# A GRU layer on one core: the order of the block sums on GpSimd, and of two matmul blocks on TensorE

## The chip, the core and the metric

The kernel runs on one core of one Trainium2 chip. Its time is that of the device, in microseconds, the median of several runs; everything is in fp32. A core has five engines with a queue of instructions each: TensorE (PE, with its weight loads PEld), VectorE (DVE), ScalarE (ACT), GpSimd (POOL) and SyncE (SP, here only DMAs). They meet through semaphores: an instruction waits until a count is reached, and everything behind it in the same queue waits with it.

## The reference

`x` is 16 sequences of 512 steps with 512 channels. A GRU runs over the steps and its projected state is added to `x`:

```python
Xz = einsum('btc,hc->tbh', X, Wxz) + bxz     # Xr, Xh likewise
def step(H, xs):
    xz, xr, xh = xs
    Z = sigmoid(xz + H @ Whz.T + bhz)
    R = sigmoid(xr + H @ Whr.T + bhr)
    H_tilda = tanh(xh + R * H @ Whh.T + bhh)
    H_new = Z * H + (1.0 - Z) * H_tilda
    return H_new, H_new @ Whq.T + bhq
x = x + transpose(Ys)
```

The steps depend on each other, so each has a chain: R matmuls, R gate, reset state, H matmuls, tanh, new state. The products of `x` with the three Wx don't depend on the state and fill the gaps.

## The kernel before

A **turn** is eight steps (`s8` = 0 to 7 below called step 0 to step 7); there are 64 turns, of which 60 run in loops. `t` = 8n is the first step of turn n, and a half (four steps) has the number 2n or 2n + 1.

**Each step on TensorE** (`steps`): `recur(R)`, `recur(Z)`, one block of the output product, `recur(H)`, and then a gap with products of x (`x_gap`) and of the output, ahead of the next step's `recur(R)`. `recur` has 32 matmuls of 128 columns, which wait in three parts for the three parts of the state (R) or of the reset state (H).

**Each step on VectorE** (`turn`): transposes of R (from PSUM); three reset multiplies (L1207, both inputs in SBUF), each behind its R gate; the transpose of Z; in steps 0 and 4 `z22_first` and `z22_second`; "kept" (L1234, gate Z times state); transposes of H; four scans (L1156), which give the new state. Ahead of that, in steps 0 and 4, come `state_sums`, four sums whose last increments `ys4_ready`. **On ScalarE** go the gates and copies between PSUM banks: `d_to_c` in step 1, `a_to_b` and `z21_second` in step 5, `put_u` and `put_v`, which bring the finished x products to the gates' banks.

**The x products** are made for eight steps at a time (a batch, k) by a two-level Winograd form of block matrix multiplication: seven products, each of seven blocks of 96 columns, in the banks a, b, c and d. Names such as 1A, 4A, 6D mean product 1, 4, 6, of which the first three blocks (`FIRST`) are summed in bank a and the last four (`SECOND`) in bank d. Between products, banks are copied or read out:

- `z22_first(k)` (L1129) reads bank a into `z_of` and frees it for 4A; `z22_second(k)` (L1143) reads bank d and frees it for 4D. `z12_first`, `z12_second` do the same from bank c.
- 4A is issued in the gap of step 0 (`batch_goes_on(0)`), 4D in the gap of step 4 (`batch_ends`); 6D in the gap of step 0 and 1A in that of step 4 (`batch_begins(0)`) stand beside them.

**GpSimd** makes the sums. `x_sum` and `x_sub_sum` (four each) sum the input; `combine_11`, `combine_21` and `combine_x2` (seven each a batch, called 11(1) to 11(7) and so on, all L318) turn `z_of` into the x parts that `put_u` and `put_v` read. 11 and 21 have 96 columns each, x2 has 192. Each chain is serial: op m waits for op m - 1. Their order and times are written out by hand in GpSimd's `turn`: `after_state(t + s)` waits for the state ahead of step s, `after_reset(t + s)` for the last reset multiply of step s, `after_kept(t + s)` for its "kept", and `after_sums(2n)` for `state_sums` (`ys4_ready`), which run just ahead of the R transposes of step 0, `after_sums(2n + 1)` for those of step 4. So an op stands in a place between certain ops of VectorE.

In the kernel before, the sums of batch n - 1 begin in turn n and go on in turn n + 1 (there as n - 2): x2(6) is behind reset in step 7, x2(7) behind reset in step 0 of the next turn. `z22_first` and `z12_first` of the next batch, which overwrite places that x2(6) read, wait for six x2 sums, `z22_second` for seven.

Of the kernel before, what the change touches and what calls it, by code (L numbers as in the profile page):

```python
# [34 lines left out]
def gru(nc, x_t, x_res, h0, w_x, w_h, w_q, b_gate, b_out, out):  # L35
# [6 lines left out]
    with ExitStack() as ctx:  # L42
# [227 lines left out]
        def _(pool):  # L270
# [125 lines left out]
            def turn(n, ends=True, begins=True):  # L396
                static = isinstance(n, int)
                first, second = static and n == 0, static and n == 1
                ends = ends and not first
                before = not static or n >= 2  # L400
                t = 8 * n

                if first:
                    after_reset(t)
                    w_t3(2)
                    after_state(t + 1)
                    w_t3(3)
                    output_biases()
                    after_reset(t + 1)
                    w_sub3(V0)  # L410
                elif second:
                    after_sums(2 * n)
                    w_sub3(T1)
                    after_state(t + 1)
                    w_sub3(T4)
                elif before:
                    after_sums(2 * n)
                    combine_21(4, n - 2)
                    after_reset(t)
                    combine_x2(7, n - 2)  # L420
                    after_kept(t)
                    combine_21(5, n - 2)
                    after_state(t + 1)
                    combine_21(6, n - 2)
                    combine_21(7, n - 2)
                if ends:
                    after_state(t + 1)
                    combine_11(1, n - 1)
                if begins:
                    after_state(t + 2)  # L430
                    x_sum(1, n)
                    x_sum(2, n)
                if ends:
                    after_reset(t + 2)
                    combine_11(2, n - 1)
                    after_kept(t + 2)
                    combine_11(3, n - 1)
                if begins:
                    after_state(t + 3)
                    x_sum(4, n)  # L440
                    x_sum(3, n)
                if first:
                    after_reset(t + 3)
                    w_sub3(V1)
                    after_sums(2 * n + 1)
                    w_sub3(U1)
                    after_reset(t + 4)
                    w_sub3(T3)
                if ends:
                    after_reset(t + 3)  # L450
                    combine_11(4, n - 1)
                    after_kept(t + 3)
                    combine_11(5, n - 1)
                    after_sums(2 * n + 1)
                    combine_11(6, n - 1)
                    after_reset(t + 4)
                    combine_x2(1, n - 1)
                    after_kept(t + 4)
                    combine_11(7, n - 1)
                if begins:  # L460
                    after_state(t + 5)
                    x_sub_sum(1, n)
                if ends:
                    after_state(t + 5)
                    combine_x2(2, n - 1)
                    after_reset(t + 5)
                    combine_x2(3, n - 1)
                    after_kept(t + 5)
                    combine_21(1, n - 1)
                if begins:  # L470
                    after_state(t + 6)
                    x_sub_sum(2, n)
                if ends:
                    after_state(t + 6)
                    combine_x2(4, n - 1)
                    after_reset(t + 6)
                    combine_x2(5, n - 1)
                    after_kept(t + 6)
                    combine_21(2, n - 1)
                if begins:  # L480
                    after_state(t + 7)
                    x_sub_sum(4, n)
                    x_sub_sum(3, n)
                if first:
                    after_reset(t + 7)
                    w_sub3(T2)
                if ends:
                    after_reset(t + 7)
                    combine_x2(6, n - 1)
                    after_kept(t + 7)  # L490
                    combine_21(3, n - 1)

            nc.gpsimd.memset(zeros[:], 0.0).then_inc(zeros_ready, 1)
            nc.gpsimd.memset(ones[:], 1.0).then_inc(ones_ready, 1)
# [18 lines left out]
        def _(pe):  # L513
# [226 lines left out]
            def batch_goes_on(c, k):  # L740

                if c == 0:
                    pe.wait_ge(b_put_d, k)
                    x_products(d_bank, 6, SECOND, (0, 1))
                    pe.wait_ge(w_sub3_made, 5)
                    x_products(d_bank, 6, SECOND, (2, 3)).then_inc(p6d_done, 1)
                    pe.wait_ge(z22a_out, k)
                    x_products(a_bank, 4, FIRST).then_inc(p4a_done, 1)
                elif c == 1:
                    x_products(b_bank, 2, SECOND).then_inc(p2d_done, 1)  # L750
                    pe.wait_ge(c_put_d, k)
                    x_products(d_bank, 7, SECOND, (0,))
                elif c == 2:
                    x_products(d_bank, 7, SECOND, (1, 2, 3)).then_inc(p7d_done, 1)
                    x_products(c_bank, 3, SECOND, (0,))
                else:
                    x_products(c_bank, 3, SECOND, (1, 2, 3)).then_inc(p3d_done, 1)
                    pe.wait_ge(b_started_d, k)
                    x_products(b_bank, 5, SECOND, (0, 1))
                    pe.wait_ge(w_sub3_made, 6)  # L760
                    x_products(b_bank, 5, SECOND, (2, 3)).then_inc(p5d_done, 1)
# [41 lines left out]
            with nc.body("four_steps", valid_engines=[PE]):  # L803
                def now():
                    return (pe.snap(halves, min_val=1, max_val=2 * turns),
                            pe.snap(steps_done, min_val=4, max_val=8 * turns))

                def within(c):

                    if c == 1:  # L810
                        batch_now.append(pe.snap(batch, min_val=1, max_val=turns))
                        here.append(pe.mark_branch_hint_location())
                    elif c == 2:
                        pe.reg_add(halves, halves, 1)
                    elif c == 3:
                        pe.reg_add(steps_done, steps_done, 4)

                def batch_gap(c):
                    k = batch_now[0]
                    with pe.If_ne(begins, 0):  # L820
                        batch_begins(c, k)
                        if c == 0:
                            with pe.If_ne(batch, 1):
                                batch_ends(k - 1)
                        if c == 3:
                            pe.reg_mov(begins, 0)
                    with pe.Else():
                        batch_goes_on(c, k)
                        if c == 3:
                            pe.reg_mov(begins, 1)  # L830
                            pe.reg_add(batch, batch, 1)

                here, batch_now = [], []
                steps(now, batch_gap, within)
                back = pe.br_lt(steps_done, 8 * turns - 12, on_true="four_steps", on_false="last_steps")
                back.branch_hint(here[0])
# [212 lines left out]
        def _(dve):  # L1049
# [67 lines left out]

            n_first, n_second = 3 * BLOCK, 4 * BLOCK

            def read_x2(k, sums):  # L1120

                if not isinstance(k, int) or k > 0:
                    dve.wait_ge(made_x2, 7 * k - 7 + sums)

            def z22_first(k):
                dve.wait_ge(p7a_done, k + 1)
                dve.wait_ge(p5a_out, k + 1)
                read_x2(k, 6)
                nc.vector.tensor_tensor(z_place(3, 0, 3), a_bank[:, 0:n_first], p5_first[:], ALU.add  # L1129
                                        ).then_inc(z22a_out, 1)  # L1130

            def z12_first(k):
                dve.wait_ge(p3a_done, k + 1)
                dve.wait_ge(p5a_out, k + 1)
                read_x2(k, 6)
                nc.vector.tensor_tensor(z_place(1, 0, 3), c_bank[:, 0:n_first], p5_first[:], ALU.add
                                        ).then_inc(z12a_out, 1)

            def z22_second(k):
                dve.wait_ge(p7d_done, k + 1)  # L1140
                dve.wait_ge(p5d_out, k + 1)
                read_x2(k, 7)
                nc.vector.tensor_tensor(z_place(3, 3, 7), d_bank[:, 0:n_second], p5_second[:], ALU.add  # L1143
                                        ).then_inc(z22d_out, 1)

# [176 lines left out]
```

## Time and profile before

| | |
|---|---|
| median of 3 runs | 2110.22 us (2110.0 to 2113.01) |
| the profiled execution | 2110.0 us, of which the span from first to last instruction is 2108.2 us |
| TensorE busy | 2084.8 us (99%) |
| VectorE, ScalarE, GpSimd busy | 1568.6 (74%), 1226.9 (58%), 885.1 us (42%) |
| granted TensorE clock | full speed in all 40 slices of the span |
| DMA | 58.39 MB, mean 28 GB/s |

TensorE is the fullest engine from the first slices to the last but one. The 1.8 us between the time and the span lie around the first and last instruction. Busy time of TensorE counts matmuls whose ends are modelled, so short waits between them can be hidden in it.

### The profile page before, as it was taken

How to read it: one execution, taken by the hardware profiler on the slowest of the kernel's cores; microseconds unless marked ns; L12 is line 12 of the kernel's file. 1: busy time of each engine (PE TensorE's matmuls, PEld its weight loads, DVE VectorE, ACT ScalarE, POOL GpSimd, SP SyncE). 2: the span in 40 equal slices, each digit the busy share in tenths (PEclk: the TensorE clock that was granted, in tenths of full speed). 3: DMA queues.
4: the chain of work that ended last, by engine and by line, in shares of the span. 5: the costliest groups of instructions: out<-in, count | busy, mean ns of one | idle time of the engine just before them, and what ended most of it. 6: DMA issues, size and time to landing. Idle time of an engine off the chain costs nothing.

```text
span 2108.2 us, 204973 instructions
## 1 busy us (share of the span) xinstructions
PE 2084.8 (99%) x88464; PEld 2069.1 (98%) x88464; DVE 1568.6 (74%) x9106; ACT 1226.9 (58%) x5994; POOL 885.1 (42%) x1830
## 2 busy tenths in 40 slices
PE   9899999999999999999999999999999999999997
PEld 7899999999999999999999999999999999999997
DVE  4777777777777777777777777777777777777776
ACT  2465566565556556665655565565656565655654
POOL 3344444444444444444444444444444444444431
PEclk9999999999999999999999999999999999999999
DMA  4010100000000101000000001000000000010000
GB/s 162 18 29 19 27 25 22 27 25 22 27 25 20 30 17 27 26 21 27 25 22 27 25 20 30 18 27 27 20 27 25 22 27 25 20 30 20 25 23 24
DMA packets 84285, 58.39 MB, mean 28 GB/s; under 512 B 9490, under 2 KB 75410, under 8 KB 83474
## 3 DMA queue, kind: packets, MB, share of 16 engines
q1 hardware_dynamic: 84240, 57.81, 9.2%
q8 instruction: 28, 0.46, 0.1%
q14 instruction: 13, 0.11, 0.0%
q10 hardware_dynamic: 4, 0.02, 0.0%
HBM read 41.01 MB, written 16.78 MB: 27 GB/s over the span
## 4 chain that ended last, share of the span: by engine, by line
PE 98%; DMA 1%; DVE 1%; issue 1%; ACT 0%; SPq 0%; DVEq 0%
PE u_bank L628 42%; PE v_bank L628 21%; PE y_bank L559 9%; PE d_bank L527 8%; PE b_bank L527 7%; PE a_bank L527 6%; PE c_bank L527 3%; DMA w_all<-in_w_x 0%; PE u_bank L544 0%; PE b_bank L544 0%; PE a_bank L544 0%; DVE pre_t L1052 0%; DVE scanned L1156 0%; PE c_bank L544 0%; DMA out<-y_io 0%
## 5 line engine op out<-in xcount | busy, mean ns | idle before, releaser
L1052 DVE STREAM_TRANSPOSE pre_t<-u_bank 128x32 f32<-128x32 f32 (+1 forms) x3072 | 455.6, 199 | 186.8 <-PE u_bank L628 144.7
L628 PE MATMUL u_bank<-wh,scanned 128*16 128x128 f32 (+1 forms) x16384 | 542.4, 273 | 11.0 <-DVE scanned L1156 7.4
L318 POOL TENSOR_TENSOR x_parts<-z_of 128x96 f32<-128x96 f32 x744 | 338.4, 458 | 506.3 <-DVE h_sums L1072 237.2
L628 PE MATMUL u_bank<-wh,reset_state 128*16 128x128 f32 (+1 forms) x16384 | 542.4, 273 | 2.5 <-DVE reset_state L1207 2.5
L628 PE MATMUL v_bank<-wh,scanned 128*16 128x128 f32 (+1 forms) x16384 | 542.2, 273 | 2.2 <-issue 2.2
L628 PEld LDWEIGHTS v_bank<-wh,scanned 128*16 128x16 f32 (+1 forms) x16384 | 455.0, 104 | 3.0 <-issue 2.9
L628 PEld LDWEIGHTS u_bank<-wh,scanned 128*16 128x16 f32 (+1 forms) x16384 | 428.0, 103 | 15.1 <-DVE scanned L1156 7.6
L628 PEld LDWEIGHTS u_bank<-wh,reset_state 128*16 128x16 f32 (+1 forms) x16384 | 428.0, 104 | 3.3 <-issue 2.3
L1040 ACT ACTIVATE scan_on<-pre_t 128x16 f32<-128x16 f32 (+1 forms) x1536 | 238.2, 219 | 296.0 <-DVE pre_t L1052 296.0
L318 POOL TENSOR_TENSOR z_of<-z_of 128x96 f32<-128x96 f32 x558 | 255.3, 457 | 261.7 <-DVE scan_on L1234 136.1
L1014 ACT ACTIVATE r_gate<-pre_t 128x16 f32<-128x16 f32 (+1 forms) x1536 | 234.8, 215 | 174.9 <-DVE pre_t L1052 167.4
L1156 DVE TENSOR_TENSOR_SCAN scanned<-scan_by,scan_on 128x32 f32<-128x32 f32 x2048 | 300.9, 209 | 28.6
L1234 DVE TENSOR_TENSOR scan_on<-z_gate,scanned 128x64 f32<-128x64 f32 x512 | 116.7, 228 | 187.6 <-ACT z_gate L1033 178.2
L1207 DVE TENSOR_TENSOR reset_state<-r_gate,scanned 128x16 f32<-128x16 f32 (+1 forms) x1536 | 223.0, 182 | 35.6 <-ACT r_gate L1014 8.0
L1032 ACT ACTIVATE scan_by<-pre_t 128x64 f32<-128x64 f32 x512 | 136.1, 266 | 128.8 <-DVE pre_t L1052 111.8
L527 PE MATMUL d_bank<-w_sub,x_sub 128*32 128x96 f32 x5952 | 179.7, 246 | 0.0
L1052 DVE STREAM_TRANSPOSE pre_t<-v_bank 128x128 f32<-128x128 f32 x512 | 162.2, 317 | 2.2 <-PE v_bank L628 2.2
L559 PE MATMUL y_bank<-wq_sums,h_sums 128*32 128x64 f32 x6144 | 157.0, 219 | 1.4 <-issue 1.4
L527 PEld LDWEIGHTS d_bank<-w_sub,x_sub 128*32 128x32 f32 x5952 | 140.8, 110 | 0.1
L559 PEld LDWEIGHTS y_bank<-wq_sums,h_sums 128*32 128x32 f32 x6144 | 132.2, 110 | 1.7 <-issue 1.6
L527 PE MATMUL a_bank<-w_all,x_all 128*32 128x96 f32 x3968 | 127.6, 246 | 0.0
L1033 ACT ACTIVATE z_gate<-pre_t 128x64 f32<-128x64 f32 x512 | 122.8, 240 | 0.0
(141 smaller groups left out, 2810.6 us busy)
## 6 DMA issues: line engine op xcount, KB each, us to landing
y_io<-in_x_res SPq DMA_DIRECT2D x256, 64.0 KB, 2.0
out<-y_io SPq DMA_DIRECT2D x256, 64.0 KB, 1.6
x_all<-in_x_t SPq DMA_DIRECT2D x62, 256.0 KB, 2.6
w_all<-in_w_x SPq DMA_DIRECT2D x2, 1536.0 KB, 7.8
wh<-in_w_hr SPq DMA_DIRECT2D x1, 1024.0 KB, 11.1
wh<-in_w_hz SPq DMA_DIRECT2D x1, 1024.0 KB, 14.5
wh<-in_w_hh SPq DMA_DIRECT2D x1, 1024.0 KB, 16.5
wq<-in_w_q SPq DMA_DIRECT2D x1, 1024.0 KB, 6.3
```

What stands on the lines that cost most here:

```text
L318: nc.gpsimd.tensor_tensor(*of, ALU.add).then_inc(made, 1)
L527: mm = nc.tensor.matmul(to[Q * j:Q * (j + 1), BLOCK * at:BLOCK * (at + 1)], of, by[:, j, :], start=False, stop=True, skip_group_check=True)
L559: mm = nc.tensor.matmul(y_bank[Q * j:Q * (j + 1), at:at + YW], of(m), w(m, j), start=False, stop=(m == half - 1), skip_group_check=True)
L628: mm = nc.tensor.matmul(gate_rows(g, par, slice(Q * j, Q * j + rows)), of, wh[g][:, m, P * j:P * (j + 1)], start=False, stop=(m == G - 1), ...
L1014: nc.scalar.activation(r_gate[:, a:b], pre_t[R][:, a:b, mine], ACT.Sigmoid).then_inc(r_ready[h], 1)
L1032: nc.scalar.activation(z_not, pre_t[Z][:, :, mine], ACT.Sigmoid, scale=-1.0)
L1033: nc.scalar.activation(z_gate[:], pre_t[Z][:, :, mine], ACT.Sigmoid).then_inc(z_ready, 1)
L1040: nc.scalar.activation(cand[:, a:b], pre_t[H][:, a:b, mine], ACT.Tanh).then_inc(cand_ready[h], 1)
L1052: nc.vector.transpose(flat(pre_t[g][:, a:b]), gate_part(g, par, a, b)).then_inc(done, 1)
L1156: mm = nc.vector.tensor_tensor_scan(scanned[:, par, m, (1 + s) * B:(2 + s) * B, :].rearrange("p b k -> p (b k)"), scan_by[:, m].rearrange( ...
L1207: nc.vector.tensor_tensor(reset_state[:, a:b, B:2 * B], r_gate[:, a:b], old[:, a:b], ALU.mult).then_inc(reset_ready[h], 1)
L1234: nc.vector.tensor_tensor(kept, z_gate[:], old, ALU.mult).then_inc(kept_ready, 1)
```

## The change

Three things. On GpSimd the sums stand in another order: x2(6) moves from the end of a turn to after_sums in the next one, with x2(7) right behind it and no anchor between; the other sums are shifted against their anchors. On VectorE `z22_first` and `z12_first` wait for all seven x2 sums in place of six, and `z22_second` no longer waits for them. On TensorE 4A goes ahead of 6D in the gap of step 0, and 4D (`batch_ends`) ahead of 1A in that of step 4.

```diff
                 elif before:
                     after_sums(2 * n)
+                    combine_x2(6, n - 2)
+                    combine_x2(7, n - 2)
+                    after_reset(t)
+                    combine_21(3, n - 2)
+                    after_kept(t)
                     combine_21(4, n - 2)
-                    after_reset(t)
-                    combine_x2(7, n - 2)
-                    after_kept(t)
+                    after_state(t + 1)
                     combine_21(5, n - 2)
-                    after_state(t + 1)
                     combine_21(6, n - 2)
+                    after_reset(t + 1)
                     combine_21(7, n - 2)
                 if ends:
-                    after_state(t + 1)
+                    after_kept(t + 1)
                     combine_11(1, n - 1)
                 if begins:
                     after_state(t + 2)
                     x_sum(1, n)
+                    after_reset(t + 2)
                     x_sum(2, n)
-                if ends:
-                    after_reset(t + 2)
-                    combine_11(2, n - 1)
-                    after_kept(t + 2)
-                    combine_11(3, n - 1)
-                if begins:
                     after_state(t + 3)
                     x_sum(4, n)
                     x_sum(3, n)
...
                 if ends:
                     after_reset(t + 3)
+                    combine_11(2, n - 1)
+                    after_kept(t + 3)
+                    combine_11(3, n - 1)
+                    after_sums(2 * n + 1)
                     combine_11(4, n - 1)
-                    after_kept(t + 3)
                     combine_11(5, n - 1)
-                    after_sums(2 * n + 1)
+                    after_reset(t + 4)
                     combine_11(6, n - 1)
-                    after_reset(t + 4)
-                    combine_x2(1, n - 1)
                     after_kept(t + 4)
                     combine_11(7, n - 1)
...
                 if ends:
                     after_state(t + 5)
+                    combine_x2(1, n - 1)
+                    after_reset(t + 5)
                     combine_x2(2, n - 1)
-                    after_reset(t + 5)
-                    combine_x2(3, n - 1)
-                    after_kept(t + 5)
-                    combine_21(1, n - 1)
...
                 if ends:
                     after_state(t + 6)
+                    combine_x2(3, n - 1)
+                    after_reset(t + 6)
                     combine_x2(4, n - 1)
-                    after_reset(t + 6)
-                    combine_x2(5, n - 1)
                     after_kept(t + 6)
-                    combine_21(2, n - 1)
+                    combine_21(1, n - 1)
...
                 if ends:
                     after_reset(t + 7)
-                    combine_x2(6, n - 1)
+                    combine_x2(5, n - 1)
                     after_kept(t + 7)
-                    combine_21(3, n - 1)
+                    combine_21(2, n - 1)
...
             def batch_goes_on(c, k):
                 if c == 0:
+                    pe.wait_ge(z22a_out, k)
+                    x_products(a_bank, 4, FIRST).then_inc(p4a_done, 1)
                     pe.wait_ge(b_put_d, k)
                     x_products(d_bank, 6, SECOND, (0, 1))
                     pe.wait_ge(w_sub3_made, 5)
                     x_products(d_bank, 6, SECOND, (2, 3)).then_inc(p6d_done, 1)
-                    pe.wait_ge(z22a_out, k)
-                    x_products(a_bank, 4, FIRST).then_inc(p4a_done, 1)
...
                     with pe.If_ne(begins, 0):
-                        batch_begins(c, k)
                         if c == 0:
                             with pe.If_ne(batch, 1):
                                 batch_ends(k - 1)
+                        batch_begins(c, k)
...
-            def read_x2(k, sums):
+            def read_x2(k):
                 if not isinstance(k, int) or k > 0:
-                    dve.wait_ge(made_x2, 7 * k - 7 + sums)
+                    dve.wait_ge(made_x2, 7 * k)
...
             def z22_first(k):
...
-                read_x2(k, 6)
+                read_x2(k)
...
             def z12_first(k):
...
-                read_x2(k, 6)
+                read_x2(k)
...
             def z22_second(k):
...
-                read_x2(k, 7)
```

## Rows read from the trace of the kernel before

**Rows 1.** Page, part 1: busy us (share of the span) and instructions of each engine.
```profile
PE 2084.8 (99%) x88464; PEld 2069.1 (98%) x88464; DVE 1568.6 (74%) x9106; ACT 1226.9 (58%) x5994; POOL 885.1 (42%) x1830
```

**Rows 2.** Windows, one turn: length, busy of PE, PEld, DVE, ACT, POOL, PEclk, DMA.
```profile
1013.70:1045.87 32.17, 32.17 (x1396) 32.16 (x1388) 24.23 (x143) 19.24 (x95) 13.89 (x30) 1.00 0.08 24
```

**Rows 3.** Waits, whole run: us in total, times, longest.
```profile
PE u_bank L628 <- DVE scanned L1156: 7.4, 11, 0.9
...
POOL x_sub L301 <- PE d_bank L527: 50.5, 61, 0.9
```

**Rows 4.** Timeline, step 0: start us, us, engine, line, op, tiles, count, [idle before].
```profile
1011.86 0.23 DVE L1072 TENSOR_TENSOR h_sums<-scanned,h_sums 128x64 f32<-128x64 f32 x1
...
1012.27 0.39 POOL L318 TENSOR_TENSOR x_parts<-z_of 128x96 f32<-128x96 f32 x1 [2.04 <-DVE h_sums L1072]
...
1012.54 0.43 DVE L1207 TENSOR_TENSOR reset_state<-r_gate,scanned 128x16 f32<-128x16 f32 x3
...
1012.83 0.83 PEld L628 LDWEIGHTS u_bank<-wh,reset_state 128*16 128x16 f32 x32
1012.88 1.06 PE L628 MATMUL u_bank<-wh,reset_state 128*16 128x128 f32 x32
...
1013.13 0.60 POOL L318 TENSOR_TENSOR x_parts<-z_of 128x192 f32<-128x192 f32 x1 [0.47 <-DVE reset_state L1207]
1013.15 0.42 DVE L1129 TENSOR_TENSOR z_of<-a_bank,p_first 128x288 f32<-128x288 f32 x1
...
1013.65 0.57 PEld L527 LDWEIGHTS d_bank<-w_sub,x_sub 128*32 128x32 f32 x24
...
1013.76 0.68 PE L527 MATMUL d_bank<-w_sub,x_sub 128*32 128x96 f32 x24
```

**Rows 5.** Timeline of POOL, step 2: two sums, the second waits for the first.
```profile
1019.26 0.46 POOL L282 TENSOR_TENSOR x_all<-x_all 128x128 f32<-128x128 f32 x1 [2.70 <-DVE scanned L1156]
1019.79 0.45 POOL L285 TENSOR_TENSOR x_all<-x_all 128x128 f32<-128x128 f32 x1
```

**Rows 6.** Two lines (ns min/median/max), and timeline of the first turns.
```profile
L1107 DVE TENSOR_TENSOR w_sub<-w_all x7: 533/550/1324, 32.5 to 72.7; 128x384 f32<-128x384 f32 x7
...
L1207 DVE TENSOR_TENSOR reset_state<-r_gate,scanned x1536: 161/176/243, 28.3 to 2101.3; 128x16 f32<-128x16 f32 x128, 128x32 f32<-128x32 f32 x64
...
72.59 1.01 POOL L382 TENSOR_TENSOR w_sub<-w_all 128x384 f32<-128x384 f32 x1 [2.26 <-DVE reset_state L1207]
72.69 1.32 DVE L1107 TENSOR_TENSOR w_sub<-w_all 128x384 f32<-128x384 f32 x1
...
51.65 1.24 POOL L382 TENSOR_TENSOR w_sub<-w_all 128x384 f32<-128x384 f32 x1 [2.84 <-DVE h_sums L1072]
...
52.68 0.24 DVE L1207 TENSOR_TENSOR reset_state<-r_gate,scanned 128x16 f32<-128x16 f32 x1
```

**Rows 7.** Timeline, step 4 (the third reset from a window of its own).
```profile
1028.11 0.39 POOL L318 TENSOR_TENSOR x_parts<-z_of 128x96 f32<-128x96 f32 x1 [1.80 <-DVE h_sums L1072]
...
1028.62 0.19 DVE L1207 TENSOR_TENSOR reset_state<-r_gate,scanned 128x32 f32<-128x32 f32 x1
...
1028.99 0.52 DVE L1143 TENSOR_TENSOR z_of<-d_bank,p_second 128x384 f32<-128x384 f32 x1
...
1029.60 0.51 PE L527 MATMUL a_bank<-w_all,x_all 128*32 128x96 f32 x16
```

**Rows 8.** Timeline, last gap with x products, where 4D stands alone.
```profile
2058.71 0.52 DVE L1143 TENSOR_TENSOR z_of<-d_bank,p_second 128x384 f32<-128x384 f32 x1
...
2059.28 0.49 PEld L527 LDWEIGHTS d_bank<-w_sub,x_sub 128*32 128x32 f32 x24
2059.28 0.70 PE L527 MATMUL d_bank<-w_sub,x_sub 128*32 128x96 f32 x24
```

**Rows 9.** Timeline of ACT, steps 4 and 5: a_to_b, z21_second, R gates.
```profile
1030.46 0.40 ACT L899 COPY b_bank<-a_bank 128x288 f32<-128x288 f32 x1
...
1031.00 0.48 ACT L941 COPY z_of<-d_bank 128x384 f32<-128x384 f32 x1
...
1032.12 0.46 ACT L1014 ACTIVATE r_gate<-pre_t 128x16 f32<-128x16 f32 x3 [0.64 <-DVE pre_t L1052]
```

## The prediction

> **What bounds the kernel now.** I read the page's first part, then the windows, then the waits, then the timeline of two steps, and last the rows of single lines where two engines touch. The page gives TensorE 2084.8 us busy of a span of 2108.2 [rows 1]. That alone proves little, because the ends of matmuls are modelled, so I looked at a turn (eight steps, one batch): TensorE is busy for all of its 32.17 us at a granted clock of 1.00, VectorE for 24.2, ScalarE 19.2, GpSimd 13.9 [rows 2]; three turns that I cut out in a row (from one "kept" multiply to the same one eight steps on) were each 32.17 or 32.18 long. In the waits TensorE stands behind VectorE for 7.4 us in the whole run, 11 times [rows 3]; asked for 80 to 2050 us alone, the waits have no row for it at all. So some 60 of 64 turns run at the speed at which TensorE streams its matmuls. The change removes no matmul. In these turns it can take nothing away; it can only open a gap in TensorE's queue, and a gap is paid in full, once a turn. The work is to find which waits move to a place where they end last.
>
> The reader should see in [rows 4] how short the covers are. In step 0 z22_first (L1129) ends at 1013.15 + 0.42 = 1013.57, and TensorE's first matmul of the gap starts at 1013.76 (its weights at 1013.65). The matmul that reads what z22_first frees, 4A, comes only after 6D (32 matmuls).
>
> **Edit 1: 4A ahead of 6D, and z22_first behind all seven x2 sums.** Each alone would be harmless. Were z22_first as early as now, 4A at the head of the gap would be released at 1013.57 + 0.05 (the lag from VectorE's end to TensorE: 2058.71 + 0.52 = 2059.23 against 2059.28 [rows 8]) = 1013.62, ahead of 1013.65. But z22_first now waits for x2(7), and GpSimd starts x2(6) only behind after_sums. That anchor falls at 1011.86 + 0.23 = 1012.09, and the op behind it starts at 1012.27 today [rows 4]; x2(6) takes this place. From there:
> - x2(6), 192 columns: 1012.27 + 0.60 = 1012.87 (duration of the 128x192 op in [rows 4]).
> - x2(7) waits for x2(6). The lag of GpSimd behind itself is 1019.79 - (1019.26 + 0.46) = 0.07 [rows 5]; I take 0.08, as the hundredths are rounded: 1012.95, end 1013.55.
> - z22_first: a lag of 0.04 to 0.08 (no row shows VectorE waiting for GpSimd; bounds from nothing to the 0.18 of the anchor above; I take 0.06, near the 0.07 of [rows 5]): 1013.61, end 1014.03.
> - 4A: + 0.05 = 1014.08. The first matmul was due at 1013.76. Loss **0.32 us** a turn; bounds 0.26 and 0.44.
>
> No slack hides it: what a late weight load can absorb is the lead that it has over its matmul, 0.11 [rows 4], and this is counted, since I measure at the matmul. [rows 8] show such a case: in the last gap, where 4D already stands at the head, weights and matmul both start at 2059.28, 0.05 behind z22_second. Behind the gap nothing more is lost: "kept" moves to about 1013.61 + 0.34 = 1013.95 (VectorE starts its next op some 0.08 ahead of the end), 0.25 behind today's 1013.70 (the bound of the window in [rows 2]); the state can come no more than that later, and TensorE, which reads it, comes 0.32 later. z22_first runs with this wait for k = 1 to 61: 61 x 0.32 = **19.5 us**.
>
> **Edit 2: where GpSimd's sums meet VectorE's multiplies.** In every step today's sums start behind reset, kept or state, that is, between VectorE's ops. The rows of the start of the kernel show what happens otherwise. A weight sum of VectorE with both inputs in SBUF (L1107) has a median of 550 ns, and takes 1324 when it starts at 72.69, 0.10 behind a GpSimd sum of 1.01 (72.59) [rows 6]. Without a meeting it would end at 73.24, it ends at 74.01, so it really began at 73.46, 0.14 ahead of GpSimd's end. A reset multiply at 52.68 takes 0.24 in place of 176 ns because the sum of 51.65 ends at 52.89 [rows 6]: again release at about 52.75, 0.14 ahead. So: VectorE's op with two SBUF inputs waits until 0.14 before the end of a GpSimd sum that started first. Transposes and z22 sums have one input in PSUM and show no such thing: the 0.42 of L1129 ran wholly beside a GpSimd sum [rows 4].
> - Step 0: today's 21(4) (0.39 long) frees VectorE at 1012.27 + 0.25 = 1012.52, 0.02 ahead of the first reset (1012.54). x2(6) frees it at 1012.27 + 0.46 = 1012.73. The first reset ends 1012.90 (a reset takes 0.17), and H's weights, due 1012.83 [rows 4], load at 1012.95: up to 0.08 lost there, but this lies inside the 0.32 (TensorE waits for 4A's release anyway). The resets then follow at some 0.09, the last one at 1012.91, 0.04 ahead of x2(7) at 1012.95. Cost nothing, if that order holds.
> - Step 4: behind after_sums there now stand 11(4) and 11(5), where 11(4) stood alone. 11(4): 1028.11 + 0.39 = 1028.50 [rows 7]; 11(5) starts 1028.58, 0.04 ahead of the last reset (1028.62), and holds it until 1028.58 + 0.25 = 1028.83. Delay 0.21. H's second half can bear that (the weights' lead). Not so what follows in VectorE's order: Z transposes and z22_second move from 1028.99 to 1029.20, end 1029.72.
>
> The Trainium skill (SBUF — State Buffer, section "Who interferes with whom") has a rule for such a meeting: of a DVE instruction with two SBUF inputs and a GpSimd instruction that reads SBUF, the one that starts second blocks until the first is over. The trace agrees with the block but not with its end: 21(4) runs until 1012.66, and the three resets that start at 1012.54 beside it take their usual 0.43. By the rule's letter the sum would be larger: step 4 would lose 0.14 more, 0.32, and in step 0 the last reset would wait for all of x2(7), until 1013.55, and 4A until 1014.39, 0.63; 0.95 a turn, 58 us, 2168. I go by the rows.
>
> **Edit 3: 4D ahead of 1A in the gap of step 4.** 4D waits for z22_second. Without edit 2 that would be free: 1028.99 + 0.52 + 0.05 = 1029.56 against a first matmul at 1029.60 [rows 7]. With it, 1029.77: loss **0.17 to 0.18 us** a turn, over 61 turns (batches 2 to 62) **10.8 us**. Bounds: 0 if the last reset gets in first, 0.25 if the sum holds VectorE a full 0.39 less the lag of 0.07. I take 0.18, since the nearest row where GpSimd was first (0.10 ahead) blocked; but 0.04 is less than any row shows. 1A now ends the gap, as 4D did, whose end releases z21_second at 1031.00 today; so a_to_b (ScalarE, 1030.46 today) starts at 1031.00 + 0.18, and behind it in the queue stand z21_second and the R gates [rows 9]. 1031.18 + 0.40 + 0.48 = 1032.06, and the gates are due at 1032.12 + 0.18. Cost nothing; without the idle time ahead of the gates it would be the 0.40 of a_to_b.
>
> **Edits at no cost.** The x2 and 21 sums moved by a step are read by put_u, put_v, z11_first and z21_first one to three steps later. x_sum 2 behind reset of step 2 is needed in step 5. x_sub_sum(1) waits less for 4D (50.5 us in all today [rows 3]), on an engine that is idle more than half the time. load_x on SyncE's queue is released 0.3 earlier against TensorE, and is needed two steps later; the loads and stores behind it are unmoved. The added branch order on TensorE adds no branch ahead of matmuls that the queue does not cover. read_x2(k, 7) in z22_second falls away; it never ended last.
>
> **Sum.** 19.5 + 10.8 = 30.3, and a reset delay of 0.2 in each of the two last turns, where nothing covers it: 30.7. On the profiled execution's own 2110.0 (0.2 under the median of the three runs) that makes **2140.7 us**, +1.45%.
>
> **Rivals.** (a) The last reset of step 4 gets in ahead of 11(5): only 4A costs, 2110.0 + 19.5 = 2129.5. For it: the margin of 0.04. (b) x2(7) gets in ahead of the last reset of step 0 (margin 0.04 too): that reset then begins at 1012.95 + 0.46 = 1013.41, z22_first 0.37 behind it (as now, 1013.15 against 1012.78), ends 1014.20, 4A at 1014.25: 0.49 a turn in place of 0.32, with step 4 0.67 x 61 = 40.9, 2151. (c) The change does not bite: x2(7) is done when z22_first comes. It would have to end by 1013.35 in place of 1013.55, thus both sums in 1.08 from the anchor's op; their two durations alone are 1.20. Then 2110. (d) Faster: 4D and 4A done earlier free x_sub_sum(1) and the d bank earlier. This can pay only where TensorE is idle, in the last two turns. The wait for 4D is 50.5 / 61 = 0.8 a turn [rows 3], so two of them at most, 1.7: 2108.3. It decides only if (c) holds too.
>
> **Chances.** Both costs 0.50, (a) 0.25, (b) 0.12, the last reset or another short wait adding something between, all slower, 0.06; (c) 0.04; (d) 0.03. The point is that of the first. The range takes in (a) with its lower bound (61 x 0.26 = 15.9, 2126) and the point with 0.12 more on the first stall (7, 2148), and reaches to (b): 2126 to 2151. This measurement tells 0.2% (4.2 us) from no change: slower 0.93, same 0.04, faster 0.03.
>
> **What would show it.** A turn of 32.67 in place of 32.17. In the waits, TensorE's a_bank (L527) behind VectorE's z_of (L1129), 61 times near 0.3, and d_bank (L527) behind z_of (L1143), 61 times under 0.2; z22_first behind GpSimd. In step 0 the first reset at 0.36 in place of 0.17, in step 4 the last one at 0.40 in place of 0.19. If the turn is 32.49, (a); if 32.84, (b). The prediction is wrong if the turn stays 32.17, or if TensorE waits in a third place, which would be a sum that I moved as free.

## The result, and the profile after

The changed kernel takes 2148.6 us (median of 4 runs, 2148.4 to 2150.09) against 2111.6 (2110.0 to 2113.21) for the kernel before beside it: ratio 1.0177, 95% interval 1.016 to 1.0195. It is slower by 37 us. The forecast was 2140.7, with a range of 2126 to 2151.

The first part of the page after, which answers to [rows 1]:

```profile
PE 2119.5 (99%) x88464; PEld 2061.7 (96%) x88464; DVE 1581.4 (74%) x9106; ACT 1226.8 (57%) x5994; POOL 886.3 (41%) x1830
```

The count of instructions is the same, and TensorE still reads 99% busy. Whoever stops here sees a kernel bound by TensorE, as before. Its weight loads are the better witness: 98% of the span before, 96% after. The window of one turn, from "kept" of step 0 to the next such, answers to [rows 2] (columns as there):

```profile
1032.69:1065.48 32.79, 32.72 (x1388) 32.02 (x1384) 24.45 (x144) 19.26 (x94) 13.91 (x29) 1.00 0.08 24
```

A turn has become 32.79 us long in place of 32.17, at the same granted clock. 61 x 0.62 = 37.8 us, and this is the whole loss; the start and the last turns add about as much as they differ from run to run. The waits of the changed kernel (us in total, times, longest) answer to [rows 3]:

```profile
PEld a_bank L524 <- DVE z_of L1125: 21.2, 61, 0.4
...
DVE z_of L1125 <- POOL x_parts L318: 15.8, 60, 0.3
...
PEld d_bank L524 <- DVE z_of L1138: 15.2, 62, 0.3
```

None of the three stood in the waits of before. The first is 4A at the head of the gap of step 0, behind z22_first (now L1125), and the second is z22_first itself behind the x2 sums; the third is 4D behind z22_second (now L1138). They are booked to PEld, since the weight load carries the wait, and so they hold its usual lead of 0.11 [rows 4] too: they are 0.35 and 0.25 long, where 0.3 and under 0.2 were forecast, and the matmuls lose less. The row of PE's own waits shows nothing there, as its ends are modelled.

Step 0 of the changed kernel, timeline, answers to [rows 4]; the row of the first reset alone is from a window of its own:

```profile
1030.50 0.23 DVE L1069 TENSOR_TENSOR h_sums<-scanned,h_sums 128x64 f32<-128x64 f32 x1
...
1031.01 1.27 POOL L318 TENSOR_TENSOR x_parts<-z_of 128x192 f32<-128x192 f32 x2 [2.13 <-DVE h_sums L1069]
1031.18 0.64 DVE L1202 TENSOR_TENSOR reset_state<-r_gate,scanned 128x16 f32<-128x16 f32 x3
...
1031.69 0.79 PEld L625 LDWEIGHTS u_bank<-wh,reset_state 128*16 128x16 f32 x32
1031.69 1.07 PE L625 MATMUL u_bank<-wh,reset_state 128*16 128x128 f32 x32
1032.24 0.39 POOL L318 TENSOR_TENSOR z_of<-z_of 128x96 f32<-128x96 f32 x1
1032.31 0.46 DVE L1125 TENSOR_TENSOR z_of<-a_bank,p_first 128x288 f32<-128x288 f32 x1 [0.27 <-POOL x_parts L318]
...
1032.82 0.32 PEld L524 LDWEIGHTS a_bank<-w_all,x_all 128*32 128x32 f32 x16 [0.35 <-DVE z_of L1125]
...
1032.83 0.54 PE L524 MATMUL a_bank<-w_all,x_all 128*32 128x96 f32 x16
...
1031.18 0.46 DVE L1202 TENSOR_TENSOR reset_state<-r_gate,scanned 128x16 f32<-128x16 f32 x1
```

Count from the end of the state sums, 1030.73 here and 1012.09 in [rows 4]. H's first matmul comes 0.96 behind it, before 0.79: 0.17 late, behind a first reset that takes 0.46 in place of 0.17. The first matmul of the gap comes 2.10 behind it, before 1.67: 0.43 late, behind x2(6), x2(7) and z22_first in a row. In both places weights and matmul start together, as in [rows 8]: the lead of the weights is used up. The idle 0.27 ahead of z22_first and the 0.35 ahead of the weights are the first two waits of the list above.

Step 4, timeline, answers to [rows 7]:

```profile
1047.20 0.39 POOL L318 TENSOR_TENSOR x_parts<-z_of 128x96 f32<-128x96 f32 x1 [1.80 <-DVE h_sums L1069]
...
1047.67 0.39 POOL L318 TENSOR_TENSOR z_of<-z_of 128x96 f32<-128x96 f32 x1
...
1048.27 0.51 DVE L1138 TENSOR_TENSOR z_of<-d_bank,p_second 128x384 f32<-128x384 f32 x1
...
1048.83 0.49 PEld L524 LDWEIGHTS d_bank<-w_sub,x_sub 128*32 128x32 f32 x24 [0.24 <-DVE z_of L1138]
1048.84 0.70 PE L524 MATMUL d_bank<-w_sub,x_sub 128*32 128x96 f32 x24
...
1047.71 0.40 DVE L1202 TENSOR_TENSOR reset_state<-r_gate,scanned 128x32 f32<-128x32 f32 x1
```

11(5) starts at 1047.67, the last reset at 1047.71: the sum is first by 0.04, and the reset takes 0.40 in place of 0.19. From 11(4) to the first matmul of the gap it is 1.64, before 1.49: 0.15 late.

### The profile page after: what moved, and what is told of

It reads as the page before. It is cut to its first block, busy times and chain, and to the rows that moved or that the text cites. A ratio compares the mean times of both kernels' runs of the same rounds, so it can differ in the third digit from the quotient of the medians.

```text
span 2147.8 us, 205094 instructions
## 1 busy us (share of the span) xinstructions
PE 2119.5 (99%) x88464; PEld 2061.7 (96%) x88464; DVE 1581.4 (74%) x9106; ACT 1226.8 (57%) x5994; POOL 886.3 (41%) x1830
## 4 chain that ended last, share of the span: by engine, by line
PE 86%; DVE 6%; POOL 3%; issue 2%; ACT 1%; DMA 1%; POOLq 1%; DVEq 0%; SPq 0%
PE u_bank L625 37%; PE v_bank L625 18%; PE y_bank L556 9%; PE a_bank L524 6%; PE d_bank L524 6%; PE b_bank L524 5%; POOL x_parts L318 3%; PE c_bank L524 3%; DVE scanned L1151 2%; DVE z_of L1125 1%; DVE pre_t L1049 1%; ACT scan_on L1037 1%; DVE h_sums L1067 1%; DVE h_sums L1069 1%; DVE h_sums L1064 1%
## 5 line engine op out<-in xcount | busy, mean ns | idle before, releaser
L1202 DVE TENSOR_TENSOR reset_state<-r_gate,scanned 128x16 f32<-128x16 f32 (+1 forms) x1536 | 248.8, 200 | 36.2 <-ACT r_gate L1011 8.6
L524 PEld LDWEIGHTS d_bank<-w_sub,x_sub 128*32 128x32 f32 x5952 | 135.8, 110 | 15.2 <-DVE z_of L1138 15.2
```

Source lines behind the costliest of these rows:

```text
L524: mm = nc.tensor.matmul(to[Q * j:Q * (j + 1), BLOCK * at:BLOCK * (at + 1)], of, by[:, j, :], start=False, stop=True, skip_group_check=True)
L1202: nc.vector.tensor_tensor(reset_state[:, a:b, B:2 * B], r_gate[:, a:b], old[:, a:b], ALU.mult).then_inc(reset_ready[h], 1)
```

## The experiments

Ten kernels ran beside the changed one. This table has the changed kernel and eight of them: the turn (a window from one "kept" of step 0 to the next, near the middle of the run), the median (of four runs; of ten for TensorE's order alone, of two for the last) and the ratio to the kernel before beside it. The other two, of one run each, stand at the end, and of them only the trace is read.

| kernel | turn, us | over 32.17 | median, us | ratio, 95% |
|---|---|---|---|---|
| changed | 32.79 | 0.62 | 2148.6 | 1.0177 (1.016 to 1.0195) |
| TensorE's order alone | 32.17 | 0.00 | 2112.8 | 1.0007 (0.9997 to 1.0016) |
| sums and waits alone | 32.35 | 0.18 | 2121.5 | 1.0045 (1.0028 to 1.0062) |
| 6D first again | 32.52 | 0.35 | 2134.3 | 1.0108 (1.0091 to 1.0124) |
| anchor ahead of 11(5) | 32.63 | 0.46 | 2139.0 | 1.0129 (1.0112 to 1.0146) |
| put_v's wait first | 32.70 | 0.53 | 2142.5 | 1.0155 (1.0138 to 1.0172) |
| x2(6) in step 7 | 32.56 | 0.39 | 2137.0 | 1.0123 (1.0107 to 1.014) |
| x2(6) alone in step 7 | 32.41 | 0.24 | 2126.5 | 1.0072 (1.0055 to 1.0088) |
| 21(3) behind kept | 32.80 | 0.63 | 2148.0 | 1.0178 (1.0158 to 1.0199) |

**TensorE's order alone** (kernel before, with the two swaps on TensorE).

```diff
                 if c == 0:
+                    pe.wait_ge(z22a_out, k)
+                    x_products(a_bank, 4, FIRST).then_inc(p4a_done, 1)
                     pe.wait_ge(b_put_d, k)
...
                     x_products(d_bank, 6, SECOND, (2, 3)).then_inc(p6d_done, 1)
-                    pe.wait_ge(z22a_out, k)
-                    x_products(a_bank, 4, FIRST).then_inc(p4a_done, 1)
...
-                        batch_begins(c, k)
                         if c == 0:
                             with pe.If_ne(batch, 1):
                                 batch_ends(k - 1)
+                        batch_begins(c, k)
```

> The kernel before with TensorE's part of the change alone: 4A ahead of 6D, 4D ahead of 1A; the sums and VectorE's waits stay as they were. My theory (the two parts cost only together): z22_first still ends 0.14 ahead of TensorE's gap and z22_second 0.04 ahead of the first matmul, so the turn stays 32.17 us and the time within 0.2% of before (2110). Rival (the order of the blocks or the branches on TensorE costs by itself): a turn of 32.3 to 32.6 and 2118 to 2136.

The turn is 32.17 and the time can't be told from before. Its timeline shows how close that is (z22_first, weights, matmul of 4A):

```profile
1016.58 0.42 DVE L1129 TENSOR_TENSOR z_of<-a_bank,p_first 128x288 f32<-128x288 f32 x1
...
1017.08 0.41 PEld L527 LDWEIGHTS a_bank<-w_all,x_all 128*32 128x32 f32 x16
1017.19 0.44 PE L527 MATMUL a_bank<-w_all,x_all 128*32 128x96 f32 x12
```

z22_first ends at 1017.00, 0.08 ahead of the weights. Neither the new order nor the new branches cost anything that these runs can tell; what costs is what they now wait for.

**Sums and waits alone** (changed kernel, both swaps on TensorE undone).

```diff
-                    pe.wait_ge(z22a_out, k)
-                    x_products(a_bank, 4, FIRST).then_inc(p4a_done, 1)
                     pe.wait_ge(b_put_d, k)
...
+                    pe.wait_ge(z22a_out, k)
+                    x_products(a_bank, 4, FIRST).then_inc(p4a_done, 1)
...
+                        batch_begins(c, k)
                         if c == 0:
                             with pe.If_ne(batch, 1):
                                 batch_ends(k - 1)
-                        batch_begins(c, k)
```

> The changed kernel with TensorE's order put back: GpSimd's order and VectorE's waits are the new ones. In the trace of the changed kernel H's matmuls of step 0 come 0.16 us late behind the first reset, the gap of step 0 0.29 later still, that of step 4 0.17. My theory (the last two are waits for z22 at the head of the gaps): only the 0.16 stays, turn 32.34, 61 x 0.16 = 10, about 2120. Rival (the sums cost by themselves, whatever TensorE's order): turn 32.6 to 32.8, 2137 to 2148. Rival (reset's delay is absorbed where nothing else is late): 2110.

The turn is 32.35: the sums cost 0.18 by themselves, the late H of step 0. The two parts of the change cost 0.00 and 0.18 alone and 0.62 together, so 0.44 of the 0.62 belongs to their meeting.

**6D first again** (changed kernel, only the swap in step 0 undone).

```diff
-                    pe.wait_ge(z22a_out, k)
-                    x_products(a_bank, 4, FIRST).then_inc(p4a_done, 1)
                     pe.wait_ge(b_put_d, k)
...
                     x_products(d_bank, 6, SECOND, (2, 3)).then_inc(p6d_done, 1)
+                    pe.wait_ge(z22a_out, k)
+                    x_products(a_bank, 4, FIRST).then_inc(p4a_done, 1)
```

> The changed kernel with one thing put back, 6D ahead of 4A in step 0. My theory: the 0.29 at the head of that gap goes, the 0.16 at H and the 0.17 of step 4 stay: turn 32.51, about 2148.6 - 17.5 = 2131. Rival (z22_first is so late that TensorE waits for it at 4A's later place too, 0.69 on): nothing or little is won, 2140 to 2148.

32.52, and 2134 for an expected 2131: the wait at the head of the gap of step 0 is worth 0.27 a turn.

**Anchor ahead of 11(5)** (changed kernel).

```diff
-                    combine_11(5, n - 1)
                     after_reset(t + 4)
+                    combine_11(5, n - 1)
                     combine_11(6, n - 1)
```

> The changed kernel with one anchor moved: after_reset of step 4 stands ahead of 11(5), so that no sum runs beside the last reset multiply of step 4. My theory (11(5) holds that multiply back, and by it z22_second and 4D): the last reset takes 0.19 us again in place of 0.40, TensorE's wait for z22_second goes, turn 32.62, 2148.6 - 10.4 = 2138. Rival (4D at the head of the gap waits for z22_second anyway): the turn stays 32.79, 2148.

32.63 and 2139: one anchor moved by one line gives back 0.16 a turn, though 4D still stands at the head of its gap. Step 4 in its timeline:

```profile
1042.42 0.39 POOL L318 TENSOR_TENSOR x_parts<-z_of 128x96 f32<-128x96 f32 x1 [1.79 <-DVE h_sums L1069]
1042.69 0.43 DVE L1202 TENSOR_TENSOR reset_state<-r_gate,scanned 128x16 f32<-128x16 f32 x3
1043.29 0.39 POOL L318 TENSOR_TENSOR z_of<-z_of 128x96 f32<-128x96 f32 x1 [0.47 <-DVE reset_state L1202]
1043.31 0.52 DVE L1138 TENSOR_TENSOR z_of<-d_bank,p_second 128x384 f32<-128x384 f32 x1
...
1043.88 0.50 PEld L524 LDWEIGHTS d_bank<-w_sub,x_sub 128*32 128x32 f32 x24
1043.91 0.68 PE L524 MATMUL d_bank<-w_sub,x_sub 128*32 128x96 f32 x24
```

The three resets take their 0.43 again. The weights of 4D do come 0.05 behind z22_second's end (1043.83), late enough to shorten their lead to 0.03, and the matmul starts on time: the lead of a weight load is the slack that a late release may use.

**put_v's wait first** (changed kernel; the two waits of x2(6) in the other order).

```diff
+                    wait_put(v_put[1], 2 * (n - 1) + 1)
                     after_sums(2 * n)
-                    combine_x2(6, n - 2)
+                    combine_x2(6, n - 2, waited=True)
```

> The changed kernel with x2(6)'s wait for put_v made ahead of after_sums and no longer behind it (the same two waits, other order). In its trace x2(6) starts 0.28 behind the last of the state sums; 21(4), which stood there before, started 0.18 behind it. My theory: the 0.10 is the register work of that second wait; it goes, and both losses of step 0 shrink by 0.10 together (H from 0.16 to 0.06, 4A's wait unchanged behind it): turn 32.69, 2148.6 - 6 = 2142.5. Rival (the 0.10 belongs to the op of 192 columns): x2(6) stays at 0.28 and the turn at 32.79.

32.70 and 2142.5, as expected. In its timeline the last state sum and the two x2 sums are

```profile
1027.28 0.23 DVE L1070 TENSOR_TENSOR h_sums<-scanned,h_sums 128x64 f32<-128x64 f32 x1
1027.68 1.28 POOL L318 TENSOR_TENSOR x_parts<-z_of 128x192 f32<-128x192 f32 x2 [2.03 <-DVE h_sums L1070]
```

0.17 from the end of the one to the start of the other, where the changed kernel has 0.28. A wait that was already met cost 0.10 us a turn as long as it stood behind the one that ends last. What was tested is its place; whether the 0.10 is the arithmetic of its count in registers, as I expected, or the wait itself, this does not part.

**x2(6) in step 7** (changed kernel).

```diff
                     after_sums(2 * n)
-                    combine_x2(6, n - 2)
                     combine_x2(7, n - 2)
...
                     after_kept(t + 7)
                     combine_21(2, n - 1)
+                    combine_x2(6, n - 1)
```

> The changed kernel with x2(6) moved to the end of the turn before (behind 21(2) in step 7), so that after_sums is followed by x2(7) alone. My theory: z22_first no longer waits for GpSimd (x2(7) ends some 0.7 earlier), so the wait for 4A goes; x2(7) still holds the first reset back, but starts 0.10 earlier than x2(6) did, so H loses 0.07 in place of 0.16; step 4 keeps its 0.17: turn 32.41, 2148.6 - 61 x 0.38 = 2125. Rival (with the reset multiplies late, z22_first is late at 4A anyway): turn 32.5 to 32.7, 2131 to 2143.

The turn was 32.56, and 2137 in place of 2125: the rival's numbers, but not its mechanism. In the waits of the whole run:

```profile
PEld d_bank L524 <- DVE z_of L1138: 15.0, 62, 0.3
...
PEld u_bank L625 <- DVE reset_state L1202: 11.0, 61, 0.5
```

No row has a_bank behind z_of. 4A still heads its gap and z22_first still asks for all seven x2 sums, and TensorE does not wait for it; so it is x2(7) coming late that costs, not the number of sums asked for. What TensorE waits for is the reset state in step 0. The expectation forgot its own rule: x2(6) now meets the scans. In step 7, timeline of GpSimd and of the first scan:

```profile
1055.90 0.39 POOL L318 TENSOR_TENSOR z_of<-z_of 128x96 f32<-128x96 f32 x1 [0.36 <-DVE scan_on L1229]
1056.25 0.60 POOL L318 TENSOR_TENSOR x_parts<-z_of 128x192 f32<-128x192 f32 x1
...
1056.40 0.53 DVE L1151 TENSOR_TENSOR_SCAN scanned<-scan_by,scan_on 128x32 f32<-128x32 f32 x1
```

The scan takes 0.53 (the scans of before have a mean of 0.21), so the new state, the state sums and with them x2(7) come late, and H waits for that as well as for the held reset. The next run tests this reading.

**x2(6) alone in step 7** (changed kernel, the 21 sums one place later).

```diff
                     after_sums(2 * n)
-                    combine_x2(6, n - 2)
                     combine_x2(7, n - 2)
                     after_reset(t)
-                    combine_21(3, n - 2)
+                    combine_21(2, n - 2)
...
                     after_kept(t + 7)
-                    combine_21(2, n - 1)
+                    combine_x2(6, n - 1)
```

> The run with x2(6) in step 7 came out at a turn of 32.57 in place of 32.41. In its trace x2(6) ran behind 21(2), beside the scans of step 7, and the first scan took 525 ns in place of 225, so state sums and after_sums came late. This run tests that reading: x2(6) stands alone behind kept of step 7 (21(2) and the rest of the 21 sums each one place later, 11(1) behind state of step 2); it should let the port go 0.03 behind the time when the first scan is due. My theory: scan near 0.26, after_sums on time, H loses 0.07 to 0.10, 4A nothing, step 4 its 0.17: turn 32.41 to 32.45, 2125 to 2128. Rival (the resets' delay costs more than I think even with the anchor on time): 32.5 or more, 2131 or more.

32.41 and 2126.5. With the scan out of the way 0.15 a turn comes back and the first expectation holds: 0.07 for H and 0.17 for step 4 remain.

**21(3) behind kept** (changed kernel).

```diff
                     after_reset(t)
-                    combine_21(3, n - 2)
                     after_kept(t)
+                    combine_21(3, n - 2)
                     combine_21(4, n - 2)
```

> The changed kernel with 21(3) moved behind kept of step 0. z22_first takes 458 ns in the changed kernel and 419 before; there 21(3) starts 0.07 ahead of it. My theory for the 0.04: z22_first meets 21(3); then it takes 419 again and the turn is 32.75, about 2146. Rival (an op that starts straight from a wait shows its start-up in its duration): it stays at 458 and the turn at 32.79.

z22_first stays at 458 ns (median), with no sum beside it, and the turn at 32.80. My reading fell. That the duration holds a start-up because the op starts straight from a wait fits, but was not shown by itself.

**A sum and a memset that nobody waits for** (kernel before).

```diff
                     after_sums(2 * n)
-                    combine_21(4, n - 2)
+                    tensor_tensor(small, zeros, zeros)      (one column)
+                    tensor_tensor(spare, zeros, zeros)      (192 columns)   or   memset(spare)   (512)
                     after_reset(t)
+                    combine_21(4, n - 2)
```

> The kernel before with an extra GpSimd sum of 192 columns that reads and writes tiles which nothing else uses, behind after_sums of step 0 (a sum of one column ahead of it carries the wait; 21(4) goes behind reset). It is waited for by nobody, so only the meeting with the reset multiplies is tested. My theory (VectorE's multiply with two SBUF inputs waits until 0.14 ahead of the sum's end): the first reset of step 0 takes 0.40 to 0.55 us in place of 0.18. Rival (the multiplies were late through semaphores): 0.18.

> As the run with the extra sum, but the extra op is a memset of 512 columns, which reads nothing and takes about the same 0.52 us. By the rule that only a GpSimd instruction that reads meets VectorE's second input, the first reset of step 0 takes 0.18 us and the turn stays 32.17. Rival (any op of GpSimd that long does it): 0.4 to 0.55, as with the sum.

The last state sum, the two extra sums and the first reset beside them, then the memset and its reset (a window of its own for each reset):

```profile
1015.29 0.23 DVE L1076 TENSOR_TENSOR h_sums<-scanned,h_sums 128x64 f32<-128x64 f32 x1
...
1015.60 0.19 POOL L420 TENSOR_TENSOR small<-zeros 128x1 f32<-128x1 f32 x1 [1.93 <-DVE h_sums L1076]
1015.74 0.51 POOL L421 TENSOR_TENSOR spare<-zeros 128x192 f32<-128x192 f32 x1
...
1015.97 0.31 DVE L1211 TENSOR_TENSOR reset_state<-r_gate,scanned 128x16 f32<-128x16 f32 x1
```

```profile
1011.17 0.53 POOL L421 MEMSET spare<- 128x512 f32 x1
...
1011.42 0.18 DVE L1211 TENSOR_TENSOR reset_state<-r_gate,scanned 128x16 f32<-128x16 f32 x1
```

The same length of work in the same place holds the reset back if it reads, and not if it only writes. This takes semaphores out of the question: nobody waits for either op. (0.31 lies under the expected 0.40, as this sum is shorter, 0.51, and ends 1016.25; the reset ends 0.03 behind that.) The turns are 32.21 and 32.18. This is the rule of the Trainium skill's SBUF — State Buffer, section "Who interferes with whom": a DVE instruction with two SBUF inputs contends with a GpSimd instruction that reads SBUF, "not with one that only writes it". The trace agrees, with 0.31 against 0.18 us. In the run with the memset x2(7) also met "kept", behind 21(4):

```profile
1012.57 0.49 DVE L1238 TENSOR_TENSOR scan_on<-z_gate,scanned 128x64 f32<-128x64 f32 x1
```

0.49 in place of 0.23, and the turn did not move: a meeting costs only where its delay ends last.

The first rows also bear on the 0.10 of put_v's wait. Behind the same anchor an op with no wait of its own, the sum of one column, starts 0.08 after the state sums (1015.52 to 1015.60); 21(4), which has one (for the op before it in its chain), starts 0.18 after them [rows 4]; x2(6), which has two, 0.28. In these rows each further wait behind the one that ends last adds about 0.10.

## Why the prediction held, point by point

- **TensorE is the bound and the change can only open gaps**: right. 61 times the loss of a turn comes within 3 us of the loss of each timed kernel, and TensorE's order alone left 32.17.
- **4A waits for z22_first, that for x2(7), that for x2(6)**: the mechanism is right, the term too small. Forecast 0.32 a turn (bounds 0.26 and 0.44) for step 0, measured 0.62 less the 0.16 of step 4, so 0.46, just above the upper bound. The part that was mis-sized most is the step from the anchor to x2(6): I gave it 21(4)'s 0.18, but x2(6) has a second wait, put_v's, and takes 0.28; the run with that wait first gives back 0.09 a turn. That wait stood in the kernel's text, and the prediction left it out. z22_first took 0.46 in place of 0.42. The lag from GpSimd to VectorE was shorter than the 0.06 I took (in hundredths: x2(7) ends 1032.28, z22_first starts 1032.31). The rest, some 0.02, is the start of 4A, whose first matmuls follow each other more slowly after a stop: 0.54 for 16 of them, where 16 without a stop take 0.51 [rows 7].
- **VectorE's two-input ops wait until 0.14 ahead of the end of a GpSimd sum that started first**: right, and the base of the second cost. x2(6) ends at 1031.01 + 0.60 = 1031.61, so by the rule the hold ends at 1031.47, and with a reset's own 0.17 that makes 1031.64; the held reset ends at 1031.18 + 0.46 = 1031.64.
- **The reset's delay in step 0 costs up to 0.08, inside the wait for 4A**: H lost twice that, 0.17, again through the 0.10: the first reset takes 0.46, where 0.36 was forecast. It lay inside the other wait, as forecast, but it is what stays when that wait goes (sums and waits alone: 0.18).
- **The last reset of step 0 gets in ahead of x2(7)**: right. In the three resets' row it ends at 1031.82, without a second stop; rival (b) did not come. The time alone could not have told this: 2148.6 lies nearer to the 2151 of (b) than to 2140.7, and it is the rows that part them.
- **11(5) gets in ahead of the last reset of step 4 by 0.04, and 4D loses 0.17 to 0.18**: right. 0.40 for the reset as forecast, 0.15 at the first matmul, and 0.16 back from moving the anchor. Rival (a) hung on this margin alone. Here the forecast was also lucky, since it had no row with a margin under 0.10; in the changed kernel's trace the last reset of step 4 is held in each of its 62 batches.
- **Edits at no cost**: right. No third place, outside H and the two heads of the gaps, showed a wait of TensorE.
- **The release 0.14 ahead of the end**: 2148.6 was measured. The rule of the Trainium skill (SBUF — State Buffer, section "Who interferes with whom") by its letter would have made 2168, and the release ahead of the recorded end speaks for the rows; but the recorded ends of GpSimd are rough, and when the engine really stops reading no row shows.

In sum 0.50 forecast, 0.62 measured; 0.12 x 61 = 7.3 of the 7.9 us between 2140.7 and 2148.6.

## What to carry to other kernels

Where one engine streams without a stop, an order on another engine is worth what it leaves at the head of that engine's gaps; cost the whole chain behind the new first wait, with every wait of its first op, and compare it with the matmul's start, not the weight load's. In this kernel a long GpSimd op that reads SBUF belongs between VectorE's ops with two SBUF inputs, not beside them: look at which starts first, since 0.04 us decided 10 us here. Before an op is moved away from one such meeting, look for the next one in its new place.

## What the runs showed that I had not expected

- A wait that is already met costs 0.10 us on GpSimd's queue if it stands behind the wait that ends last, and nothing if it stands ahead of it (0.28 against 0.17 us from the anchor to the sum).
- A scan of VectorE with both inputs in SBUF is held by a GpSimd sum like a multiply: 0.53 in place of 0.21 us.
- A weight load released late costs nothing up to its lead over the matmul: in the run with the moved anchor the lead shrank from 0.11 [rows 4] to 0.03 us, with the matmul on time.
